# Encoding the imaginary state in four groups, and three matrix products per state in the interaction stage

## Chip, cores and metric

The kernel runs on the eight cores of one Trainium2 chip. Every core computes 128 of the 1024 rows of the batch with the same program; the cores do not exchange data. The metric is the device time in microseconds (us) of the slowest core. A core's engines are named as in the profile: PE (TensorE, with its weight loads as PEld), DVE (VectorE), ACT (ScalarE), POOL (GpSimd) and SP (SyncE, which here only issues transfers).

## What is computed

```python
def enc(W1, b1, g, be, W2, b2):                      # er: real part, ei: imaginary part
    h = gelu(layernorm(x @ W1.T + b1) * g + be)      # 2048 -> 2048
    return (h @ W2.T + b2).reshape(B, 4, 512)        # 2048 -> 4 states of 512
sr, si = enc(er...), enc(ei...)
qr, kr, vr = heads(sr @ Wq_r.T + ...), heads(sr @ Wk_r.T + ...), heads(sr @ Wv_r.T + ...)
qi, ki, vi = heads(si @ Wq_i.T + ...), heads(si @ Wk_i.T + ...), heads(si @ Wv_i.T + ...)
ar = qr.kr + qi.ki;  ai = qi.kr - qr.ki              # per head, state n against state m
w = softmax(sqrt(ar**2 + ai**2 + 1e-8) / 8)
attn_r = (w @ vr) @ Wo_r.T + bo_r;  attn_i = (w @ vi) @ Wo_i.T + bo_i
R = attn_r @ int_Wr[n].T - attn_i @ int_Wi[n].T      # a pair of 512x512 matrices for each state n
I = attn_r @ int_Wi[n].T + attn_i @ int_Wr[n].T
f = cos(phase between states i and j) * strength     # strength is gathered from tables
sup = sum_j f * (R, I); normalise; complex product with meas_M; amp = |.|
z = gelu(layernorm(amp @ post_W.T + post_b) ...)
y = relu(relu([z, x] @ W_top1 + b) @ W_top2 + b) @ W_top3
```

## The kernel before

**Chunks.** All matrices are in HBM as chunks of 1 MB (128 partitions by 2048 float32). SP streams them in the order in which they are used through `raw`, a ring of four buffers (L287 to L297). A chunk may be used in two ways. A *split* chunk is turned into a high half (`high`, L418, on ACT) and a low half (`low`, L1017, on DVE), both float32r, and PE then makes three matmuls where one would be needed: high by high, low by high, high by low (`three`, L664). The `raw` buffer of a split chunk is free again after `low`. A *plain* chunk is used by PE as float32 straight from `raw` (L683, L819), and its buffer is free only after the matmuls. The halves have a ring of three slots (`SLOTS`).

**Order of the work.** The order on every engine is written out by hand, with semaphores between the engines. PE goes through: layer 1 of both encoders and layer 2 of the real one (`layer`, L673); K and Q projections of the real states (`project`, L759, of kinds 0 and 1); layer 2 of the imaginary encoder, `layer(W2_I, ...)` at L803, 16 chunks of which every second one is plain, each chunk feeding all four states at once (banks 4 to 7); two of four quarters of the x part of the top layer (`top_x`, L786) around the transposes of the four states (`turn_states`); the sixteen projections of K and Q of the imaginary states (kinds 2 and 3) and V (kinds 4 and 5); the other two quarters of the top layer; the output projections (`product`), the transposes, and for each state n `state_real(n)` and `state_imag(n)` (L856, L868), four products of 512x512 in plain float32: two with W_r, two with W_i.

**Scores.** q·k products over heads are computed in units: a multiplication on DVE (L1058) and a reduction (L1061) for qi·ki, while POOL multiplies (qr+qi)·(kr-ki) (L359) and DVE reduces that too (L1071). Units of real with real are done during layer 2 of the imaginary encoder. The nine units of `SCORES` need the projections of kinds 2 and 3 and follow them (L1194 to L1217). `values` (L1183) multiplies the weights of softmax with V, three DVE instructions for each state and each of the real and imaginary parts, eight calls in all. `subtract` (L1231) forms R; ACT copies I out of its bank (`state_squares`, L562).

**The rest.** After the four states come the phases between states (DVE, POOL and PE in turn) and the measurement, whose sum M_r + M_i is made by one DVE addition (`m_sum`, L1343), from chunks that SP loads ahead into the ring of halves once that is free (`tail_w`, L301).

## Time and profile before

| | us |
|---|---|
| median of three runs | 499.33 |
| the three runs | 490.21, 499.33, 500.74 |
| the profiled execution | 492.28 |
| its span on the slowest core (core 5), first to last instruction | 490.5 |
| spans of the eight cores | 481.9 to 490.5 |

The span is what the trace shows; the execution's own time is 1.8 us longer. A busy engine is one with an instruction under way; waits for semaphores and issues of transfers do not count. The profile names the releaser of each wait, inferred from semaphore events. "PEclk" is the granted clock of TensorE as a share of full speed, 2.4 GHz.

### The profile page before, as it was taken

Reading aid. Unit: us, or ns where it says so; the run is one execution under the profiler, and the core shown is the slowest. Engines: PE = TensorE matmul, PEld = TensorE weight load, DVE = VectorE, ACT = ScalarE, POOL = GpSimd, SP = SyncE. Lnnn points to the kernel's source line nnn. Section 1 sums busy time; section 2 is a strip of 40 time slices with the busy share of each in tenths; the row PEclk is TensorE's granted clock in tenths of the full one; section 3 lists DMA queues with packets and bytes.
Section 4 is the critical chain, followed back from the end, with each engine's and each line's share of the span. In section 5 each row is a group of like instructions: output and inputs, shape, how many; then the busy total and the mean of one; then the engine's idle time right before and its main releaser. Section 6 shows DMA issues by size and latency. Waiting matters only on the chain.

```text
span 490.5 us, 4207 instructions; the slowest of 8 cores (481.9 to 490.5 us)
## 1 busy us (share of the span) xinstructions
PE 428.1 (87%) x1627; PEld 299.6 (61%) x1627; DVE 340.3 (69%) x289; ACT 222.9 (45%) x244; POOL 74.0 (15%) x46
## 2 busy tenths in 40 slices
PE   0688999899999999989899999736898999979887
PEld 0566666676766888646557788625556665434564
DVE  2558778968677774366648878999698228798552
ACT  2665566796666837513248246222214234220331
POOL 4000000032000000821000273410000003264000
PEclk9999999999999999998999999876898999988899
DMA  7999999999999990198899702204982042000000
GB/s 218 321 318 287 307 339 327 303 311 321 308 336 342 325 325 35 25 313 279 289 304 311 279 0 87 86 0 172 273 289 81 9 164 75 1 1 0 0 2 0
DMA packets 14027, 95.20 MB, mean 194 GB/s; under 512 B 1947, under 2 KB 2076, under 8 KB 2614
## 3 DMA queue, kind: packets, MB, share of 16 engines
q1 hardware_dynamic: 13878, 94.91, 59.3%
q8 instruction: 13, 0.21, 0.2%
q0 software_dynamic: 128, 0.01, 0.1%
q14 instruction: 8, 0.07, 0.1%
HBM read 94.91 MB, written 0.00 MB: 194 GB/s over the span
## 4 chain that ended last, share of the span: by engine, by line
PE 37%; DVE 24%; DMA 20%; ACT 10%; issue 6%; POOL 2%; SPq 0%; ACTq 0%; DVEq 0%; POOLq 0%
DMA raw<-w 20%; DVE w_lo L1015 8%; PE ps L819 7%; ACT w_hi L424 7%; PE ps L665 4%; PE ps L666 4%; PE ps L667 4%; DVE prod_v L1186 3%; PE ps L683 3%; PE ps L693 2%; PE ps L695 2%; PE ps L697 2%; PE ps L904 2%; DVE prod_v L1190 2%; PE ps L711 2%
## 5 line engine op out<-in xcount | busy, mean ns | idle before, releaser
L1015 DVE TENSOR_TENSOR w_lo<-raw,w_hi 128x2048 fp32r<-128x2048 f32 x66 | 155.2, 2356 | 80.6 <-ACT w_hi L424 80.4
L424 ACT ACTIVATE w_hi<-raw 128x2048 fp32r<-128x2048 f32 x66 | 126.5, 1917 | 96.8 <-DMA raw<-w 96.5
L693 PE MATMUL ps<-w_hi,x_hi 128*128 128x512 f32 x128 | 37.2, 413 | 23.6 <-DVE w_lo L1015 23.3
L819 PE MATMUL ps<-raw,a_t 128*128 128x512 f32 x128 | 56.1, 593 | 0.0
L359 POOL TENSOR_TENSOR prod_p<-q_r,k_r 128x1024 f32<-128x1024 f32 (+1 forms) x13 | 35.2, 2721 | 83.9 <-DVE q_r L1203 63.1
L693 PEld LDWEIGHTS ps<-w_hi,x_hi 128*128 128x128 f32 x128 | 23.4, 193 | 33.1 <-DVE w_lo L1015 28.9
L665 PE MATMUL ps<-w_hi,hs_hi 128*128 128x512 f32 x96 | 38.5, 401 | 3.4 <-DVE q_r L1203 2.6
L819 PEld LDWEIGHTS ps<-raw,a_t 128*128 128x128 f32 x128 | 24.0, 190 | 27.5 <-issue 27.2
L348 POOL TENSOR_TENSOR hs_lo<-row,hs_hi 128x512 fp32r<-128x512 f32 x8 | 12.5, 1563 | 181.8 <-ACT hs_hi L443 181.8
L666 PE MATMUL ps<-w_lo,hs_hi 128*128 128x512 f32 x96 | 38.1, 397 | 0.0
L667 PE MATMUL ps<-w_hi,hs_lo 128*128 128x512 f32 x96 | 38.0, 396 | 0.0
L693 PE MATMUL ps<-w_hi,hs_hi 128*128 128x512 f32 x96 | 30.5, 441 | 8.5 <-DVE w_lo L1015 8.3
L695 PE MATMUL ps<-w_lo,x_hi 128*128 128x512 f32 x128 | 35.2, 398 | 0.0
L697 PE MATMUL ps<-w_hi,x_lo 128*128 128x512 f32 x128 | 35.1, 397 | 0.0
L693 PEld LDWEIGHTS ps<-w_hi,hs_hi 128*128 128x128 f32 x96 | 17.2, 194 | 21.8 <-DVE w_lo L1015 17.5
L683 PE MATMUL ps<-raw,row 128*128 128x512 f32 x64 | 28.7, 592 | 0.0
L695 PEld LDWEIGHTS ps<-w_lo,x_hi 128*128 128x128 f32 x128 | 24.6, 192 | 5.5
L697 PEld LDWEIGHTS ps<-w_hi,x_lo 128*128 128x128 f32 x128 | 24.6, 192 | 5.3
L695 PE MATMUL ps<-w_lo,hs_hi 128*128 128x512 f32 x96 | 26.6, 401 | 0.0
L697 PE MATMUL ps<-w_hi,hs_lo 128*128 128x512 f32 x96 | 25.8, 390 | 0.0
L665 PEld LDWEIGHTS ps<-w_hi,hs_hi 128*128 128x128 f32 x96 | 18.4, 192 | 8.6 <-issue 3.5
L695 PEld LDWEIGHTS ps<-w_lo,hs_hi 128*128 128x128 f32 x96 | 18.6, 194 | 4.3
(212 smaller groups left out, 620.9 us busy)
## 6 DMA issues: line engine op xcount, KB each, us to landing
raw<-w SPq DMA_DIRECT2D x84, 1024.0 KB, 8.3
tail_w<-w SPq DMA_DIRECT2D x4, 1024.0 KB, 14.6
raw<-x SPq DMA_DIRECT2D x1, 1024.0 KB, 6.4
top_w<-top SPq DMA_DIRECT2D x1, 512.0 KB, 18.7
prow<-post_rows SPq DMA_DIRECT2D x1, 256.0 KB, 3.6
g_row<-post_rows SPq DMA_DIRECT2D x1, 256.0 KB, 3.9
be_row<-post_rows SPq DMA_DIRECT2D x1, 256.0 KB, 4.3
w3row<-w_row SPq DMA_DIRECT2D x1, 128.0 KB, 4.3
```

Of the source, the lines that this page charges most:

```text
L359: pool.tensor_tensor(prod_p[:, at:at + m1 - m0, :], a[:, n:n + 1, :].broadcast_to([P, m1 - m0, D]), b[:, m0:m1, :], ALU.mult)\
L424: act.activation(hi[:, 0:width(c)], raw[:, c % RAWS, 0:width(c)], ACT.Identity).then_inc(hi_done, 1)
L665: pe.matmul(out, lh, rh, start=start, stop=False)
L666: pe.matmul(out, lh, rl, start=False, stop=False)
L667: return pe.matmul(out, ll, rh, start=False, stop=stop)
L683: last = pe.matmul(bank(base + b), row[:, k // 4, P * (k % 4):P * (k % 4) + P], plain(c)[:, at[b]], start=k == 0, stop=False)
L693: pe.matmul(bank(base + b), a_hi[:, k, :], hi[:, at[b]], start=k == 0, stop=False)
L695: pe.matmul(bank(base + b), a_hi[:, k, :], lo[:, at[b]], start=False, stop=False)
L697: last = pe.matmul(bank(base + b), a_lo[:, k, :], hi[:, at[b]], start=False, stop=False)
L819: last = pe.matmul(out, a[:, k, :], wt[:, D * k:D * k + D], start=start and k == 0, stop=stop and k == KD - 1)
L1015: return dve.tensor_tensor(lo[:, at], raw[:, c % RAWS, at], hi[:, at].bitcast(F32), ALU.subtract)
L1186: link(dve.tensor_tensor(prod_v[:, :, :].rearrange("p m (h d) -> p (m h) d", d=HD), sm[:, 1, n, :, None].broadcast_to([P, N * HEADS, HD]), ...
```

## The change

1. **State groups.** Layer 2 of the imaginary encoder is cut by state rather than by row of the matrix: a chunk is now a 512x512 piece, `W2_I[n][j]`, for state n and quarter j of the hidden vector, gathered from HBM in rows of 2 KB (`source`). PE makes the four parts of state 0, then for n = 1, 2, 3 a group of: part 0 of state n, transposes of state n-1, part 1, one quarter of the top layer, projections of kinds 2 and 3 of state n-1, parts 2 and 3. Thirteen of the sixteen parts are plain and three are split (part 3 of states 0, 1 and 2). All four quarters of the top layer are in this stage and in one bank.
2. **Streaming order and slots.** `STREAM` gives the new order of the 24 chunks, with `K_I` and the first top quarter ahead. The split slot of a chunk is no longer its number modulo three: it is the slot whose chunk is used earliest (`slots`). The matrices of K and Q of the imaginary part hold two of the three slots until state 3 is projected, so the top quarters and the split parts follow each other through the third one.
3. **Scores.** The nine units become ten, grouped by the highest state that they need (`UNITS`), and those of states 0 to 2 are computed between the groups. Softmax is done in halves of two and two states (before: one and three). ACT takes the first V rows only when the units of state 2 are done (`early_units`).
4. **Three products.** For each state, PE makes attn_r by W_r, attn_i by W_i, and (attn_r + attn_i) by (W_r + W_i) (`state_sum`); DVE adds the transposed halves (`sum_parts`), forms R and the sum of the first two products (`subtract`, now two instructions) and I (`imaginary`). W_r + W_i is formed by a plain transfer of W_r and an accumulating transfer of W_i, issued by POOL (`add_second`). M_r + M_i is formed in the same way, in place of the DVE addition.

Cut to what the text speaks of (unchanged lines left out):

```diff
+STREAM = ["k_i", ("top", 0)] + [("w2", 0, j) for j in range(KD)] + ["q_i"]
+for n in (1, 2, 3):
+    STREAM += [("w2", n, 0), ("w2", n, 1), ("top", n)] + ["v_r"] * (n == 3) + [("w2", n, 2), ("w2", n, 3)]
+STREAM += ["v_i"]
...
+UNITS = (((0, 1, 0, 1),), ((0, 1, 1, 2), (1, 2, 0, 2)), ((0, 2, 2, 3), (2, 3, 0, 2), (2, 3, 2, 3)),
+         ((0, 2, 3, 4), (2, 3, 3, 4), (3, 4, 0, 2), (3, 4, 2, 4)))
...
+                if c == INT + 1:
+                    sp.wait_ge(w_used, used(V_I))
+                    for n in range(2):
+                        sp.dma_start(int_sum[n][:, :], w[INT + 2 * n - 1]).then_inc(sum_loaded[n], 16)
...
+                if c in (INT + 5, INT + 7):
+                    n = (c - 1 - INT) // 2
+                    sp.wait_ge(i_product, n - 1)
+                    sp.dma_start(int_sum[n - 2][:, :], w[INT + 2 * n - 1]).then_inc(sum_loaded[n - 2], 16)
...
+            def add_second(n):
+
+                pool.wait_ge(sum_loaded[n % 2], 16 * (n // 2) + 16)
+                pool.dma_start(int_sum[n % 2][:, :], w[INT + 2 * n], accum_op=ALU.add).then_inc(int_summed[n % 2], 16)
+
+            for n in range(3):
+                add_second(n)
             pool.wait_ge(wo_done, 2 * N)
             pool.wait_ge(u_done, 2)
             dot(0, 1, u_ri).then_inc(pair_pool, 1)
+            add_second(3)
+            pool.wait_ge(m_loaded, 16)
+            pool.dma_start(raw[:, M_SUM, :], w[MEAS], accum_op=ALU.add).then_inc(m_summed, 16)
...
+            for n in (0, 1, 2):
                 state_row(1, n)
+                state_split(n)
+                high(TOPX[n + 1])
+                high((W2_I[1][3], W2_I[2][3], V_R)[n])
+                row_out(2, n)
+                row_out(3, n)
...
+            act.wait_ge(early_units, 1)
+            row_out(4, 0)
+            state_split(3)
...
+            for n in (1, 2, 3):
+                state_part(n, 0)
+                turn_state(1, n - 1)
+                state_part(n, 1)
+                top_x(n)
+                project(2, n - 1)
+                project(3, n - 1)
+                state_part(n, 2)
+                state_part(n, 3)
+            project(4, 0)
+            turn_state(1, 3)
+            for i, n in STATES[STATES.index((4, 1)):]:
                 project(i, n)
...
-            def state_imag(n):
...
-                whole_square(bank(5), a_t[:, n % 2, 1], wi).then_inc(r_product, 1)
-                whole_square(bank(6), a_t[:, n % 2, 0], wi, start=False).then_inc(w_used, 1)
+            def state_sum(n):
+                if n:
+                    pe.wait_ge(i_done, n)
+                pe.wait_ge(a_summed, n + 1)
+                pe.wait_ge(int_summed[n % 2], 16 * (n // 2) + 16)
+                whole_square(bank(6), a_sum[:, n % 2], int_sum[n % 2]).then_inc(i_product, 1)
...
+            def imaginary(n):
+
+                dve.wait_ge(i_product, n + 1)
+                dve.wait_ge(dve_step, done[0])
+                dve.tensor_tensor(z_ri[1][:, n, :], bank(6), z_ri[1][:, n, :], ALU.subtract).then_inc(i_done, 1)
...
-            dve.tensor_tensor(m_sum[:, :], tail_w[0][:, :], tail_w[1][:, :], ALU.add).then_inc(m_summed, 1)
```

How the instructions move, at three places. First PE at the start of layer 2 of the imaginary encoder, before (L683 is a plain chunk, L693 to L697 the three passes of a split one):

```order
L671 MATMUL ps<-bias_t,sel 128x512
L683 MATMUL ps<-raw,row 128x512 x4
L693 MATMUL ps<-w_hi,hs_hi_65 128x512 x4
L695 MATMUL ps<-w_lo,hs_hi_65 128x512 x4
L697 MATMUL ps<-w_hi,hs_lo_66 128x512 x4
L683 MATMUL ps<-raw,row 128x512 x4
```

And PE of the changed kernel from the end of state 0 into the group of state 1 (L866 is a plain part, `v_i` holds the rows of the state to be transposed, `x_hi` and `x_lo` belong to the top quarter):

```order
L749 MATMUL ps<-bias_t,sel 128x512
L866 MATMUL ps<-raw,row 128x512 x4
L779 MATMUL ps<-ident,v_i 128x128 x4
L866 MATMUL ps<-raw,row 128x512 x4
L743 MATMUL ps<-w_hi,x_hi 128x512
L744 MATMUL ps<-w_lo,x_hi 128x512
L745 MATMUL ps<-w_hi,x_lo 128x512
```

The transposes of state 0 and a top quarter, which stood behind the whole layer, are now inside it, and eight projections follow in the same manner.

Second DVE of the changed kernel, the work between the projections of state 1 and those of state 2 (`hs_lo` and `w_lo` are the low halves, `k_r` and `q_r` the difference and the sum, `dots` the reduced scores):

```order
L1132 TENSOR_TENSOR hs_lo_66<-ps,hs_hi_65 128x512
L1104 TENSOR_TENSOR w_lo<-raw,w_hi 128x2048 x2
L1232 TENSOR_TENSOR k_r<-k_r,ps 128x512
L1236 TENSOR_TENSOR q_r<-q_r,ps 128x512
L1153 TENSOR_TENSOR v_r<-q_i,k_i 128x1024
L1143 TENSOR_REDUCE dots<-v_r 128x2x8
L1143 TENSOR_REDUCE dots<-prod_p 128x2x8
L1153 TENSOR_TENSOR v_r<-q_i,k_i 128x1024
L1143 TENSOR_REDUCE dots<-v_r 128x16
L1143 TENSOR_REDUCE dots<-prod_p 128x16
```

Before, every such unit stood behind the last chunk of the layer. The low half of a chunk now stands behind the units of the state before it, and the other way round.

Third PE at the products of state 0, before (L819) and then in the changed kernel (L910):

```order
L819 MATMUL ps<-raw,a_t 128x512 x2
L711 MATMUL ps<-ident,k_i 128x128 x4
L819 MATMUL ps<-raw,a_t 128x512 x6
L711 MATMUL ps<-ident,q_r 128x128 x4
L711 MATMUL ps<-ident,q_i 128x128 x4
L819 MATMUL ps<-raw,a_t 128x512 x8
```

```order
L910 MATMUL ps<-raw,a_t 128x512 x2
L779 MATMUL ps<-ident,first_rows 128x128 x4
L910 MATMUL ps<-raw,a_t 128x512 x6
L779 MATMUL ps<-ident,q_r 128x128 x4
L779 MATMUL ps<-ident,q_i 128x128 x4
L910 MATMUL ps<-int_sum_56,a_sum 128x512 x4
```

Eight matmuls of 128x512 became four, and they read the accumulated matrix `int_sum` and the added halves `a_sum`.

## Rows read from the trace of the kernel before

**Rows 1.** The cores view: the core that sets the time.

```profile
core 5: 490.5 us, clock 0.961
```

**Rows 2.** Windows by stage: us; busy (count) of PE, PEld, DVE, ACT, POOL; PEclk; DMA share; GB/s.

```profile
201.50:259.40 57.90, 53.09 (x165) 31.66 (x163) 34.99 (x20) 17.59 (x10) 11.73 (x5) 0.97 0.82 266
259.40:315.00 55.60, 52.38 (x236) 42.60 (x235) 48.19 (x52) 27.92 (x34) 18.01 (x7) 1.00 0.47 158
315.00:347.90 32.90, 19.48 (x59) 14.67 (x59) 27.07 (x30) 7.21 (x9) 5.65 (x2) 0.69 0.29 97
347.90:375.70 27.80, 25.61 (x95) 15.84 (x95) 27.18 (x23) 5.54 (x10) 0.00 (x0) 1.00 0.75 244
375.70:434.20 58.50, 58.49 (x181) 32.75 (x182) 33.81 (x39) 21.61 (x41) 11.72 (x6) 0.97 0.16 52
434.20:490.50 56.30, 45.76 (x154) 27.34 (x153) 34.00 (x50) 12.09 (x25) 9.02 (x5) 0.90 0.00 0
```

**Rows 3.** Waits: of PE in 201.5 to 259.4, then of DVE in 259 to 348.

```profile
PE ps L693 <- DVE w_lo L1015: 4.8, 4, 2.4
...
DVE ot_lo L1043 <- ACT ot_hi L452: 4.2, 1, 4.2
```

**Rows 4.** The chain that ended last, in order of time: start, us, what.

```profile
205.49 9.94 DMA raw<-w
...
224.41 3.43 PE ps L683 x8
...
228.76 0.91 PE ps L695 x4
...
340.11 0.77 PE ps L665
...
345.99 0.57 PE ps L711 x4
...
384.41 6.87 PE ps L819 x16
...
430.87 0.70 DVE k_r L1235
...
435.33 0.61 DVE zt L1239
```

**Rows 5.** Timeline of PE: the bias matmuls that end two neighbouring projections.

```profile
273.92 0.39 PE L671 MATMUL ps<-bias_t,sel 128*128 128x512 f32 x1
...
276.87 0.39 PE L671 MATMUL ps<-bias_t,sel 128*128 128x512 f32 x1
```

**Rows 6.** The costliest groups: the two halves of a split chunk, on DVE and ACT.

```profile
L1015 DVE TENSOR_TENSOR w_lo<-raw,w_hi 128x2048 fp32r<-128x2048 f32 x66 | 155.2, 2356 | 80.6 <-ACT w_hi L424 80.4
L424 ACT ACTIVATE w_hi<-raw 128x2048 fp32r<-128x2048 f32 x66 | 126.5, 1917 | 96.8 <-DMA raw<-w 96.5
```

**Rows 7.** Groups of DVE in 259.4 to 347.9, then its timeline at two calls of `values`.

```profile
L1058 DVE TENSOR_TENSOR prod_v<-q_i,k_i 128x1024 f32<-128x1024 f32 (+1 forms) x9 | 9.9, 1102 | 0.1
...
L1071 DVE TENSOR_REDUCE dots<-prod_p 128x16 f32<-128x1024 f32 (+1 forms) x9 | 9.9, 1096 | 4.0 <-POOL prod_p L359 4.0
...
352.20 2.29 DVE L1186 TENSOR_TENSOR prod_v<-sm,v_i 128x2048 f32<-128x2048 f32 x1
...
356.51 2.29 DVE L1186 TENSOR_TENSOR prod_v<-sm,v_r 128x2048 f32<-128x2048 f32 x1
```

**Rows 8.** Transfers: landing of `raw` in 180 to 300; POOL's queue and its issues.

```profile
DMA to landing us min/median/max: 5.8/8.3/10.6
...
q0 software_dynamic: 128, 0.01, 0.1%
...
strength<-tbl,ids_sb POOLq DMA_INDIRECT x4, 7.5
```

**Rows 9.** Timeline of POOL: the product of the states 0 and 1, first and last instruction.

```profile
407.83 1.27 POOL L382 TENSOR_TENSOR cc<-v_r 128x512 f32<-128x512 f32 x1 [87.02 <-DVE v_i L1260]
...
410.59 1.33 POOL L385 TENSOR_TENSOR cc<-cc,iw 128x512 f32<-128x512 f32 x1
```

More of the change, by code:

```diff
@@ L59, with slots @@
 RAWS, SLOTS = 4, 3
+M_SUM, TOPZ_RAW, TOP2_RAW = ((INT + i) % RAWS for i in (4, 5, 6))
 def is_plain(c):
-    return c >= INT or (W2_I[0] <= c <= W2_I[-1] and (c - W2_I[0]) % 2 == 0)
+    return c >= INT or (c in W2_I_FLAT and c not in [group[KD - 1] for group in W2_I[:3]])
 def splits(c):
     return sum(not is_plain(i) for i in range(c + 1))
-def ring(c):
-    return splits(c) - 2
-def ring_chunk(r):
-    return next(c for c in range(1, WO) if not is_plain(c) and ring(c) == r)
-def used(c):
-    return c if c < WO else c - 2
+USE = list(range(1, FIRST_W2_I))
+for n in range(N):
+    USE += [W2_I[n][0]] + ([TOPX[0], W2_I[0][1]] if n == 0 else [W2_I[n][1], TOPX[n]]) + [W2_I[n][2], W2_I[n][3]]
+USE += [K_I, Q_I, V_R, V_I]
+USE += list(range(INT, INT + 2 * N))
+def used(c):
+    return USE.index(c) + 1
+def slots():
+    last, table = [None] * SLOTS, {}
+    for c in range(1, WO):
+        if not is_plain(c):
+            s = min(range(SLOTS), key=lambda i: -1 if last[i] is None else used(last[i]))
+            table[c] = s, last[s]
+            last[s] = c
+    return table
+SLOT = slots()
 def width(c):
@@ L204, in build @@
         sm = place("sm", [P, 2, N, N * HEADS], F32)
-        mx = [place(f"mx{h}", [P, 2, (1, N - 1)[h] * HEADS], F32, d0 + 512 * h) for h in range(2)]
+        mx = [place(f"mx{h}", [P, 2, 2 * HEADS], F32, d0 + 512 * h) for h in range(2)]
         stats = place("stats", [P, 4, 6], F32, d0 + 256)
@@ L462, in rows_out @@
                     row_out(i, n)
-            for c in range(K_I):
-                if not is_plain(c):
-                    high(c)
+            for c in range(FIRST_W2_I):
+                high(c)
                 if c == RAWS + 2:
@@ L677, in layer @@
                     at = [slice(512 * b, 512 * b + 512) for b in range(4)]
-                    if is_plain(c):
-                        if before is not None:
-                            before(k)
-                        loaded(c)
-                        for b in range(4):
-                            last = pe.matmul(bank(base + b), row[:, k // 4, P * (k % 4):P * (k % 4) + P],
-                                             plain(c)[:, at[b]], start=k == 0, stop=False)
-                        assert k < KX - 1
-                        last.then_inc(w_used, 1)
-                        continue
                     ready(c)
@@ L881, in _ @@
                 turn_out(1, c)
-            state_imag(0)
+            state_sum(0)
             for c in range(2):
@@ L1128, in _ @@
-            dve.wait_ge(pr_done, 1)
-            dve.wait_ge(w_used, used(W2_I[-1]))
-            for n in (2, 3):
-                dve.tensor_copy(row[:, n, :], bank(4 + n)).then_inc(s_rows_dve, 1)
+            dve.wait_ge(w_used, used(W1[1][-1]))
+            for i in range(4):
+                row_stats(1, i)
+            layer_norm_scales(1, 4)
+            scales(1)
+            dve.wait_ge(turned, T_S[0] + N)
+            for i in range(4):
+                normalise(1, i)
             low(K_I)
-            for n in range(N):
+            low(TOPX[0])
@@ new lines, in _, with difference @@
+            dve.wait_ge(qkv_rows, state_at(1, N - 1))
+            score_real(0, 0)
+            score_real(1, 0)
+            low(W2_I[0][3])
+            low(Q_I)
+            score_real(0, 2)
+            score_real(1, 2)
+            dve.wait_ge(dve_step, done[0])
+            dve.wait_ge(pool_read, halves[0])
+            def difference(n):
+                dve.wait_ge(qkv_rows, state_at(2, n))
+                dve.tensor_tensor(k_[0][:, n, :], k_[0][:, n, :], bank(QKV_BANK[2] + n), ALU.subtract).then_inc(k_diff, 1)
@@ L1218, in _ @@
-            added(1, 1)
-            dve.wait_ge(pool_read, halves[0])
-            dve.sem_inc(scores_done, 1)
-            low(TOPX[3])
+            for n in (0, 1):
+                state_low(n)
+                low(TOPX[n + 1])
+                low(W2_I[n + 1][3])
+                difference(n)
+                total(n)
+                for unit in UNITS[n]:
+                    score_unit(unit, v_[0])
+            state_low(2)
+            low(TOPX[3])
+            low(V_R)
+            difference(2)
@@ new lines, in _ @@
+            total(2)
+            score_unit(UNITS[2][0], v_[0])
+            score_unit(UNITS[2][1], v_[0])
+            score_unit(UNITS[2][2], v_[0])
+            dve.wait_ge(dve_step, done[0])
+            dve.sem_inc(early_units, 1)
+            state_low(3)
+            low(V_I)
+            difference(3)
+            total(3)
+            dve.wait_ge(w_used, used(W2_I[3][3]))
+            score_unit(UNITS[3][0])
+            added(0, 0)
+            score_unit(UNITS[3][1])
+            maxima(0)
@@ L1320, in _ @@
             subtract(1)
+            imaginary(1)
             square_sum(1)
             zeros(1)
+            sum_parts(2)
             units(1)
```

419 lines of the change are left out of this document (217 added, 202 removed).

## The prediction, made before the changed kernel was run

> **What bounds the kernel now.** I read the cores view first: core 5 sets the time with a span of 490.5 us [rows 1]. The profiled execution took 492.3 us, so 1.8 us lie outside the span. It is near the lower end of the three timed runs (490.2 to 500.7, median 499.3); my number is for an execution like the profiled one. Then I cut the span by stage [rows 2]:
>
> - 201.5 to 259.4, layer 2 of the imaginary encoder: PE is busy 53.1 of 57.9 us, DVE only 35.0. PE waits 4.8 us for low halves [rows 3], behind them a late chunk: the ring stood full until PE had used its first plain chunk, then the next split one took 9.9 us to come [rows 4].
> - 259.4 to 315, projections: PE 52.4 of 55.6 and DVE 48.2 of 55.6 are both nearly full.
> - 315 to 347.9, scores and softmax: PE has 19.5 us of work and a granted clock of 0.69; DVE is busy 27.1 and has 4.2 us of one wait [rows 3]. DVE sets the pace.
> - 347.9 to 375.7, six calls of `values`: DVE 27.2 of 27.8. It is the bound.
> - 375.7 to 434.2, output projections and state products: PE is busy without a gap, DVE 33.8 of 58.5.
> - 434.2 to the end, 56.3 us in which DVE, POOL, PE and ACT take turns.
>
> So score work that is moved ahead of 259.4 leaves a full DVE for an idle one, and matmuls saved after 375.7 are on the path. The question is what the groups and the third product cost in return.
>
> **Part 1, the groups (201.5 to the start of the six `values`).** PE's units of work: a plain chunk 3.43 us, a split one three passes of 0.91, 2.73 us [rows 4]; a projection with its bias 276.87 - 273.92 = 2.95 us [rows 5]. Up to the last projection of kind 3, the changed PE has 13 plain parts (44.6), 3 split ones with a bias (8.9), 4 top quarters (11.1 with the bias), 8 projections of kinds 2 and 3 and two of kind 4 (29.5), and the transposes (1.7): 95.8 us, so 297.3 without a wait. Five chunks more are plain: 5 x 0.70 = 3.5 us more on PE, in exchange for 5 x (2.36 + 1.92) us on DVE and ACT [rows 6].
>
> Waits: (a) The top quarter of the first group is streamed when PE has used the third part of state 0 (201.5 + 13.2 = 214.7), behind another chunk. The least landing was 5.8 us [rows 8], a second chunk comes 3.4 later; with halves of 1.92 and 2.36 it is ready at 228.1. PE is there at 225.0: 3.1 us. (b) In the groups of states 2 and 3 the quarter's high half stands on ACT behind the eviction of the transposed state, so it cannot start before 3.43 (part 0) + 0.44 (transpose) + 0.6 us; with its halves it is ready 8.9 us after the start of the group, where PE wants it after 7.3: 1.6 us each, 3.1 together. The next chunks are plain or have time. (c) The units of state 2 start when its projections are evicted and take 11 us with POOL's latency; then ACT may evict V and the state that `project(2, 3)` needs. PE waits 1.3 us. In all 7.5 us, against 4.8 before: the last projection of kind 3 ends at 305.
>
> DVE then has: low half of V_i and sum and difference (done at 308.6, since the slot of V_i is free only after `project(2, 3)`), four units, of which three take 3.6 us each (three instructions of 1.2) and one 2.0 [rows 7]: 12.8; two calls of `values` at 356.51 - 352.20 = 4.3 us [rows 7]: 8.6; two low halves of W_o, 4.7; two of the attention output, 1.4; small instructions of the softmax, about 5. Sum 32.5. Waits, by the nearest rows: one for POOL's first product and one for Exp behind a high half (2 us each, my estimate), one for the first output projection, which runs at the lower clock, 5.9 us from 340.11 to 345.99 [rows 4], so that DVE stands some 4.5 us as it did before (4.2 us [rows 3]), and one for the Exp of the second half, which now stands behind ACT's transposed product (1 us). 308.6 + 32.5 + 9.5 = 350.6: the six `values` start 2.7 us *later* than at 347.9. That is the result of this part: the work moved ahead is bought with waits of PE and by scores of state 3 that are as late as ever. Bounds: if PE never waited, 7.5 us sooner; if each top chunk landed after 10.6 us, the largest of the landings, instead of 5.8 [rows 8], three times 4.8 = 14.4 us later.
>
> **Part 2, `values` and the state products.** Before, the third output projection starts 27.8 us after the six `values` start. Now it needs only five of them (21.5) and `sum_parts` 0.7, two pairs of low halves 2.0, `subtract` and `imaginary` 2.1: 26.3 us, 1.5 less. Then PE: `state_imag` of 6.87 us [rows 4] becomes `state_sum` of 3.43, for four states; that of state 0 lies beside `values` and gives nothing, the other three give 10.3. One of them is half lost: ACT makes the squares and roots of state 0 ahead of the transposed products of state 1, and these squares now wait for all `values`; `state_real(1)` starts 2.0 us later than PE could. From start of `values` to the end of the last product: 86.3 before, 86.3 - 1.5 - 10.3 + 2.0 = 76.5 now.
>
> At the end there are three more additions on the path: `subtract(3)` has two instructions (+0.7), `imaginary(3)` (0.7) comes between the last product and ACT's square, and, since `imaginary(2)` waits for `state_sum(2)`, DVE gets to `subtract(3)` 2.7 us after its product (before at once, 430.87 being 3.4 us ahead of PE's end at 434.2 [rows 2, 4]). The sum of squares of state 3 started 1.1 us after PE's end (435.33 [rows 4]) and will start 4.5 after it: +3.4. The removed `m_sum` filled a gap there and gives nothing of itself.
>
> **Part 3, the accumulating transfers.** The trace has none: POOL's queue moved 0.01 MB, and its nearest row is the gather, 7.5 us to landing [rows 8]. Below, a chunk needs what a plain one does, 5.8; above I take four times that, 23 us. The transfer that matters is the one of state 3: POOL issues it after the product of states 0 and 1, which ended at 411.9 [rows 9], 22.3 us ahead of PE's last product; two `state_sum` in between are shorter by 3.4 each, and the last of them, itself 3.4 long, is the one that wants it. So 22.3 - 6.9 - 3.4 = 12.0 us are free, and I cost it at nothing; at 23 us it costs 11.0. Those of states 0 to 2 have over 25 us. The ten more MB fall where DMA is idle: its share was 0.16 and 0.00 in the last two stages [rows 2].
>
> The Trainium skill speaks against this place twice. "SBUF — State Buffer", in the note on DVE blocking DMA under "SBUF: two separate sides", says that the descriptors of a transfer issued from GpSimd are written by GpSimd through a port pair that DVE can hold. "Collectives: The Full Stack", section "The bandwidth ceiling", says that a reduction in flight is slower because it reads two sources, about half the rate of a copy. By these the transfer would take up to 11.6 us (twice 5.8, an estimate from the page's factor and the row) and more beside a busy DVE, so the 12.0 us could just be used up; no run here shows it yet.
>
> **Sum.** Start of `values` +2.7, from there to the end of the products -9.8, after them +3.4: -3.7 us. Span 486.8, execution 488.6; I say 488.
>
> **Rivals.** (1) *The groups run at PE's rate.* The ring then refills earlier than I think and the waits (a) to (c) vanish. For it: landing and halves miss PE's time by 1.6 to 3.1 us only. Against: ACT's order is fixed, and (b) follows from it. -3.7 - 7.5 = -11.2: 481. (2) *Top chunks come late*, which makes it slower: in each group the one free split slot and the in-order stream put landing, high half, low half and PE in series. From a landing of 5.8 on each us counts three times; at 10.6 it is +14.4, together +10.7: 503. For it: the median landing is 8.3, and twelve plain chunks now come in 2 KB rows. Against: the long landings belong to several chunks in flight, and DMA has room, 5 chunks in some 24 us. It is slower than no change from a landing of 7.1 on. (3) *The accumulated W_r + W_i of state 3 is late*: 0 to 11 us; half, 5.5, gives 494, and the whole 499. For it: the trace has no such transfer, and the gather of almost no data took 7.5 us. Against: 12.0 us of cover. The two rules above speak for it. (4) *The saved matmuls give nothing*, because DVE, with 2.1 us more for each state, sets the pace after 375.7: then the 10.3 us are lost and it takes 499. Against: DVE has 33.8 us of work in 58.5, and gains 6.3 and loses 4.
>
> **Chances.** My forecast (some us around 488) 0.42; rival 1 0.31, nearly all of it beyond 2%; rival 2 0.12, nearly all of it slower beyond 2%; rivals 3 and 4 0.15, nearly all within. 2% is 10 us here, about what a measurement of this kernel can tell from no change. So faster 0.31, same 0.57, slower 0.12. The range of 474 to 501 takes in rival 1 with better clocks, rivals 3 and 4 whole, and most of rival 2.
>
> **What would show it.** Right: DVE starts the six `values` at 348 to 354; the waits of PE inside the groups are for low halves of top quarters, under 10 us in all; after the third output projection PE runs without a gap but for some 2 us ahead of `state_real(1)`, and has 12 matmuls of 0.86 us a state; the tail from PE's last product is 3 us longer. Wrong: PE waits for `int_summed`, that is `state_sum` stands behind a POOL transfer (part 3); `values` start before 345 (rival 1) or after 358 (rival 2); DVE has no gaps in the last PE stage (rival 4).

## The result, and the profile after

The changed kernel took 503.4 us (median of ten runs, 495.8 to 508.7) beside 491.6 for the kernel before on the same chip. In eight of its thirteen executions, the profiled one among them, two or four cores had a lower granted clock than the rest (here cores 4 and 5, 0.91 against 0.96), so all ratios compare the other executions (median 496.1 us), and of the profiled one I read core 2 and leave cores 4 and 5 out of the means. The changed kernel is 1.2% slower (ratio 1.0121, 95% interval 1.0088 to 1.0155), where I had forecast 3.7 us less.

The cores view of the changed kernel, beside [rows 1]:

```profile
core 2: 492.7 us, clock 0.958
...
core 5: 502.3 us, clock 0.908
```

I cut the span at three points that the timeline shows on every core: S, PE's first plain part of the imaginary states; T, the third call of `values`, which opens the run of six; E, the end of PE's last state product. The windows view of core 2 (columns as in [rows 2]), before, with a cut at the last `q_r` sum too:

```profile
199.40:311.60 112.20, 105.30 (x400) 74.25 (x399) 82.89 (x72) 45.67 (x43) 29.79 (x12) 0.98 0.65 215
311.60:343.80 32.20, 18.79 (x59) 14.05 (x59) 27.59 (x30) 7.21 (x9) 5.63 (x2) 0.73 0.29 102
343.80:430.10 86.30, 84.06 (x276) 48.58 (x277) 61.01 (x61) 27.15 (x51) 11.72 (x6) 0.98 0.35 113
430.10:483.60 53.50, 41.41 (x155) 25.13 (x153) 33.93 (x50) 12.09 (x25) 9.03 (x5) 1.00 0.00 0
```

and after, the first rows being state 0 and the group of state 1:

```profile
202.10:218.30 16.20, 16.18 (x50) 9.06 (x48) 14.16 (x8) 4.42 (x3) 13.46 (x4) 1.00 0.43 136
218.30:247.90 29.60, 24.66 (x80) 15.75 (x81) 16.10 (x15) 6.22 (x6) 1.59 (x1) 0.94 0.72 229
...
312.20:357.30 45.10, 30.38 (x122) 22.56 (x121) 36.37 (x47) 16.48 (x22) 11.19 (x6) 0.85 0.70 210
357.30:438.70 81.40, 67.99 (x212) 39.48 (x211) 65.31 (x70) 23.68 (x45) 12.23 (x9) 0.87 0.59 173
438.70:492.70 54.00, 43.04 (x155) 25.78 (x153) 33.28 (x49) 11.63 (x24) 8.90 (x5) 0.97 0.00 1
```

The last `q_r` sum starts 110.1 us after S, before 112.2: the groups win 2 us up to there. From it to T it takes 45.1 us against 32.2: 12.9 us are lost, with DVE busy 36.4 of 45.1. From T to E it is 81.4 against 86.3.

The three stretches of every profiled run, each a mean over the eight cores (six for the changed kernel), with the ratio of the times beside the kernel before (the runs of the experiments below stand here too):

| kernel | S to T | T to E | E to end | T to end | ratio (95%) |
|---|---|---|---|---|---|
| before | 144.5 | 85.7 | 54.9 | 140.6 | 1 |
| after | 155.2 | 77.8 | 56.3 | 134.1 | 1.0121 (1.0088 to 1.0155) |
| groups_only | 155.5 | 84.9 | 55.0 | 139.9 | 1.0241 (1.0214 to 1.0267) |
| products_only | 143.3 | 79.1 | 58.1 | 137.2 | 0.9930 (0.9908 to 0.9952) |
| early_transfer | 155.2 | 75.1 | 61.6 | 136.7 | 1.0078 (1.0049 to 1.0108) |
| early_low | 151.0 | 77.3 | 57.9 | 135.3 | 1.0017 (0.9996 to 1.0039) |
| held_products | 148.1 | 77.0 | 57.6 | 134.6 | 0.9948 (0.9907 to 0.9988) |
| products_early | 144.4 | 77.6 | 58.8 | 136.4 | 0.9955 (0.9908 to 1.0001) |
| warm_tail | 155.6 | 75.0 | 58.8 | 133.7 | 1.0089 (1.0050 to 1.0129) |
| combined | 147.8 | 75.0 | 59.1 | 134.1 | 0.9951 (0.9923 to 0.9980) |
| before_low | 141.6 | 85.9 | 54.5 | 140.4 | 0.9911 (0.9872 to 0.9949) |
| products_low | 140.9 | 80.9 | 57.2 | 138.1 | 0.9856 (0.9811 to 0.9901) |
| products_low_held | 141.5 | 81.3 | 57.0 | 138.3 | 0.9888 (0.9847 to 0.9928) |
| no_part_sums | 148.1 | 74.4 | 58.6 | 132.9 | 0.9877 (0.9834 to 0.9920) |
| held_first | 147.8 | 77.3 | 57.4 | 134.7 | 0.9897 (0.9789 to 1.0004) |
| top_first | 146.5 | 78.0 | 56.8 | 134.8 | 0.9930 (0.9853 to 1.0006) |

Row two less row one: S to T +10.7 us (forecast +2.7), T to end -6.5 (forecast -9.8 and +3.4, that is -6.4). The loss is in the first stretch alone, so that is where I looked.

PE's waits of the changed kernel, core 2, 202 to 440 us (us in all, times, longest):

```profile
PE ps L743 <- DVE ot_lo L1132: 14.1, 3, 9.7
PE ps L743 <- DVE w_lo L1104: 6.8, 3, 4.1
...
PE ps L910 <- DMA int_sum<-w: 4.2, 1, 4.2
```

Three things to follow: a wait of 9.7 us for the low half of an attention output (before, on this core, PE stood 2.3 us ahead of the same product), one of 4.1 us for the low half of a top quarter, and one of 4.2 us for an accumulated sum, which I had costed at nothing.

The first, in the timelines of ACT, DVE and PE on that core:

```profile
332.20 0.60 ACT L522 ACTIVATE ot_hi<-ps 128x512 fp32r<-128x512 f32 x1 [2.22 <-PE ps L779]
346.97 0.60 ACT L522 ACTIVATE ot_hi<-ps 128x512 fp32r<-128x512 f32 x1 [14.18 <-PE ps L779]
```
```profile
333.30 1.22 DVE L1153 TENSOR_TENSOR prod_v<-q_i,k_i 128x1024 f32<-128x1024 f32 x1
...
336.81 2.28 DVE L1289 TENSOR_TENSOR prod_v<-sm,v_i 128x2048 f32<-128x2048 f32 x1
...
341.11 0.69 DVE L1132 TENSOR_TENSOR ot_lo<-ps,ot_hi 128x512 fp32r<-128x512 f32 x1
...
347.60 0.69 DVE L1132 TENSOR_TENSOR ot_lo<-ps,ot_hi 128x512 fp32r<-128x512 f32 x1 [3.60 <-ACT ot_hi L522]
```
```profile
341.91 0.77 PE L743 MATMUL ps<-wo_hi,ot_hi 128*128 128x512 f32 x1 [9.75 <-DVE ot_lo L1132]
342.47 0.63 PE L744 MATMUL ps<-wo_lo,ot_hi 128*128 128x512 f32 x1
...
346.34 0.60 PE L779 MATMUL ps<-ident,q_i 128*128 128x128 f32 x4
```

The high half is there at 332.8. DVE makes a score unit and the imaginary values first and comes to the low half at 341.1. So PE stands 9.75 us, and since PE then takes the whole product (341.9 to 346.3, its matmuls taking 0.63 us at first and 0.39 at the end) before the transpose of the imaginary output, DVE stands 3.6 us for the second high half.

The second, DVE and POOL of the same core at the first half of the softmax:

```profile
316.30 1.22 DVE L1143 TENSOR_REDUCE dots<-prod_p 128x16 f32<-128x1024 f32 x1 [1.03 <-POOL prod_p L418]
317.63 2.45 DVE L1249 TENSOR_TENSOR sm<-dots 128x64 f32<-128x64 f32 x1
320.00 0.21 DVE L1250 TENSOR_TENSOR sm<-dots 128x64 f32<-128x64 f32 x1
...
323.26 2.33 DVE L1275 TENSOR_TENSOR sm<-sm,mx 128x64 f32<-128x64 f32 x1
```
```profile
313.01 6.99 POOL L418 TENSOR_TENSOR prod_p<-q_r,k_r 128x1024 f32<-128x1024 f32 x3 [13.92 <-DVE q_r L1236]
323.12 2.39 POOL L418 TENSOR_TENSOR prod_p<-q_r,k_r 128x1024 f32<-128x1024 f32 x1 [3.13 <-DVE dots L1143]
```

Two operations on 64 elements a partition take 2.45 and 2.33 us; the next one, the same in form, takes 0.21. Each long one ends with a product of POOL: 320.0 and 325.5.

### The profile page after: what moved, and what is told of

Its sections match the earlier page's. It is cut to its first block, busy times and chain, and to the rows that moved or that the text cites. A ratio compares the mean times of both kernels' runs of the same rounds, so it can differ in the third digit from the quotient of the medians.

```text
span 502.3 us, 4084 instructions; the slowest of 8 cores (485.5 to 502.3 us)
## 1 busy us (share of the span) xinstructions
PE 432.1 (86%) x1575; PEld 304.7 (61%) x1575; DVE 336.1 (67%) x295; ACT 211.9 (42%) x234; POOL 73.6 (15%) x49
## 4 chain that ended last, share of the span: by engine, by line
PE 43%; DVE 25%; DMA 17%; ACT 9%; issue 3%; POOL 3%; SPq 0%; ACTq 0%; POOLq 0%; DVEq 0%
DMA raw<-w 14%; DVE w_lo L1104 7%; PE ps L743 6%; PE ps L744 5%; PE ps L745 5%; ACT w_hi L492 5%; PE ps L910 5%; PE ps L761 4%; PE ps L765 4%; PE ps L763 4%; DVE prod_v L1289 3%; PE ps L866 3%; DMA int_sum<-w 3%; DVE dots L1143 2%; POOL prod_p L418 2%
## 5 line engine op out<-in xcount | busy, mean ns | idle before, releaser
L1104 DVE TENSOR_TENSOR w_lo<-raw,w_hi 128x2048 fp32r<-128x2048 f32 x61 | 142.5, 2340 | 79.1 <-ACT w_hi L492 79.0
L866 PE MATMUL ps<-raw,row 128*128 128x512 f32 x104 | 51.2, 643 | 0.0
L745 PE MATMUL ps<-w_hi,hs_lo 128*128 128x512 f32 x108 | 44.0, 408 | 0.0
L744 PE MATMUL ps<-w_lo,hs_hi 128*128 128x512 f32 x108 | 44.0, 408 | 0.0
L763 PE MATMUL ps<-w_lo,x_hi 128*128 128x512 f32 x128 | 36.4, 409 | 0.0
L866 PEld LDWEIGHTS ps<-raw,row 128*128 128x128 f32 x104 | 21.0, 205 | 23.0 <-issue 22.0
L743 PE MATMUL ps<-wo_hi,ot_hi 128*128 128x512 f32 x32 | 15.7, 491 | 15.8 <-DVE ot_lo L1132 15.8
L910 PE MATMUL ps<-raw,a_t 128*128 128x512 f32 x64 | 28.4, 594 | 0.6 <-issue 0.6
L743 PEld LDWEIGHTS ps<-w_hi,hs_hi 128*128 128x128 f32 x108 | 21.8, 202 | 6.0 <-issue 1.8
L745 PEld LDWEIGHTS ps<-w_hi,hs_lo 128*128 128x128 f32 x108 | 21.7, 201 | 4.4
L910 PEld LDWEIGHTS ps<-raw,a_t 128*128 128x128 f32 x64 | 12.0, 190 | 14.5 <-issue 14.3
```

The source lines that it names most:

```text
L743: pe.matmul(out, lh, rh, start=start, stop=False)
L744: pe.matmul(out, lh, rl, start=False, stop=False)
L745: return pe.matmul(out, ll, rh, start=False, stop=stop)
L763: pe.matmul(bank(base + b), a_hi[:, k, :], lo[:, at[b]], start=False, stop=False)
L866: last = pe.matmul(out, row[:, j, P * k:P * k + P], plain(c)[:, D * k:D * k + D], start=j == 0 and k == 0, stop=False)
L910: last = pe.matmul(out, a[:, k, :], wt[:, D * k:D * k + D], start=start and k == 0, stop=stop and k == KD - 1)
```

## The experiments

**The change in two halves.** groups_only is the change with the interaction of before: four products a state, `m_sum` by DVE. products_only is the kernel before with the three products, the accumulating transfers and the last matrices in `raw`:

```
 groups_only, from the changed kernel          products_only, from the kernel before
-state_sum(n)      [1 product, int_sum]        -state_imag(n)     [2 products]
+state_imag(n)     [2 products]                +state_sum(n)      [1 product, int_sum]
-sum_parts, imaginary, add_second              +sum_parts, imaginary, add_second
+m_sum             [by DVE]                    -m_sum             [by DVE]
                                               +sp.wait_ge(w_used, used(TOPX[3]))  [now ahead of int_sum's loads]
```

> The change without its three products: state groups, the new order of projections and scores, the new halves of the softmax; the interaction with four products a state, m_sum by DVE, as before. Theory 1: from the start of the imaginary states to the third values 154 to 156 us against 142 to 146, from there to the last product 85 or 86 as before, the tail as before; the time 8 to 11 us over before, ratio 1.016 to 1.023. Rival (the groups are harmless, and the loss comes from the transfers): ratio 0.998 to 1.004.

> The kernel before with the second and third part of the change alone: three products a state, the sums of matrices by accumulating transfers, the last matrices in raw; the projections stay in the order of before (the two late top chunks and the DVE add to top_part too). Theory 1 (the groups cost what the change lost, the three products give what was predicted): from the third values to the last product 76 to 78 us on a core that waits for no sum, against 85; the tail 2 to 4 us longer; the time 3 to 7 us under before, ratio 0.985 to 0.994. Rival (the accumulating transfers cost more than the matmuls give): PE waits several us for int_sum in more than one state, ratio 1.00 or over.

Measured: 1.0241 and 0.9930. S to T is 155.5 us with the groups and 143.3 without, T to end 139.9 and 137.2. So the groups alone lose 2.4%, and the products alone gain 0.7%; the two sum to +1.7%, the change lies at +1.2%. The rival that the transfers bring the loss has fallen.

**The fourth accumulating transfer, issued earlier.**

```
+            add_second(3)
             pool.wait_ge(wo_done, 2 * N)
             pool.wait_ge(u_done, 2)
             dot(0, 1, u_ri).then_inc(pair_pool, 1)
-            add_second(3)
```

> The changed kernel with one move: GpSimd issues the fourth accumulating transfer before the dot of states 0 and 1 and not behind it, so the transfer is issued some 6 to 8 us earlier. Theory 1 (the sum of state 3 comes late because its issue stands behind GpSimd's product): PE's wait for it (0 to 4.2 us by core) goes, the slowest core gains 1 to 3 us of the changed kernel, ratio to before 1.006 to 1.010. Rival (the transfer is slow by contention with the other loads of that time and lands as late, or the wait hides behind DVE): ratio 1.012 as the changed kernel.

T to E became 74.8 to 75.4 us on all eight cores (74.9 to 81.4 before the move), so the wait did come from the issue behind POOL's product. But the gain is given back behind E: 61.6 us to the end instead of 56.3. The ratio, 1.0078, lies beside the changed kernel's with overlapping intervals. In the changed kernel itself, too, the cores whose PE waited 2.1 to 4.2 us for the sum (0, 1, 2, 5) took 133.2 to 135.5 us from T to end, the others 132.8 to 133.4.

Where it went, in windows of core 3 of this kernel, from E on:

```profile
428.60:434.60 6.00, 1.73 (x5) 0.42 (x3) 5.30 (x5) 1.26 (x2) 4.03 (x3) 0.88 0.51 105
434.60:440.60 6.00, 3.09 (x4) 1.51 (x5) 5.84 (x6) 1.36 (x2) 1.71 (x2) 0.50 0.00 0
...
446.60:491.60 45.00, 38.26 (x137) 25.54 (x135) 21.84 (x37) 9.68 (x21) 4.33 (x2) 0.84 0.00 1
```

DVE is full (5.3 and 5.8 of 6 us) and PE waits for it, 7.2 us for `wj` (the weights between states, which DVE makes) against 3.2 before on this core. The granted clock falls to 0.50, the lower level of 1.2 GHz, and is 0.84 on the mean of the last 45 us. On core 1, where it came back to 1.00, E to end is 58.3 us; here it is 63.0.

**Matmuls without use in that wait.**

```
+            keep_warm(0, 24)
             pe.wait_ge(w_part, 1)
```

> The changed kernel with the early transfer, and 24 matmuls without use, the kernel's own kind for that, into a free bank while PE waits 7.2 us for DVE's weights behind the last product. There the granted clock of cores fell to 0.50 and stood at 0.81 for the rest of the tail on some of them (63 us from the last product to the end, against 58 on a core at 1.00). Theory 1 (idle PE loses the clock, and the tail pays): 55 to 58 us on every core, ratio to before 1.000 to 1.004 against 1.0078. Rival (DVE's serial work sets the tail, the clock is a bystander, or it falls by another cause): ratio 1.006 to 1.010.

In its profile E to end is 58.2 to 59.3 us on every core; none has the 62 to 63 of the run before. Core 3 again:

```profile
428.60:434.60 6.00, 6.00 (x25) 4.27 (x24) 5.30 (x5) 1.27 (x2) 4.03 (x3) 1.00 0.40 113
434.60:440.60 6.00, 4.19 (x10) 1.99 (x9) 5.86 (x6) 1.35 (x2) 1.83 (x2) 0.79 0.01 3
...
446.60:486.80 40.20, 32.33 (x134) 21.45 (x132) 20.78 (x36) 9.68 (x21) 4.33 (x2) 0.99 0.00 1
```

The times don't confirm it: 1.0089 against 1.0078, intervals overlapping. What the clock of the tail is worth over many runs stays open.

**The low half of the first output, made earlier.** In the kernel of the change:

```
             score_unit(UNITS[3][2])
+            split_low(S_O[0], 0, ot_hi[:, 0], ot_lo[:, 0])
             dve.wait_ge(qkv_rows, state_at(5, N - 1))
             values(1, 0)
...
-            split_low(S_O[0], 0, ot_hi[:, 0], ot_lo[:, 0])
             low(WO + 1)
```

> The changed kernel with one move: DVE makes the low half of the turned real output of state 0 ahead of the imaginary values of state 0 and not behind them, its high half is there some 4 us earlier. Theory 1 (the first product stood on the chain into the third values, since the transpose of the imaginary output is queued behind it on PE): the product starts 6 to 9 us earlier, DVE's idle of 3.6 us for the second high half goes, the third values start 3 to 5 us earlier, ratio to before 1.003 to 1.007. Rival (DVE's own work sets the start of the third values): it starts at most 1 us earlier, ratio 1.010 to 1.014.

S to T 151.0 us against 155.2, as theory 1 had it; the ratio, 1.0017, is a little below its range. The low half now stands at 334.35 on core 2, and the second one at 341.46 finds its high half ready:

```profile
334.35 0.68 DVE L1132 TENSOR_TENSOR ot_lo<-ps,ot_hi 128x512 fp32r<-128x512 f32 x1
...
341.46 0.68 DVE L1132 TENSOR_TENSOR ot_lo<-ps,ot_hi 128x512 fp32r<-128x512 f32 x1
```

**GpSimd's products, held back.** On top of that move:

```
-                for unit in units_of:
+                for i, unit in enumerate(units_of):
+                    if (n, i) == (3, 2):
+                        pool.wait_ge(mag_in, 1)
+                    if (n, i) == (3, 3):
+                        pool.wait_ge(lo_done, splits(WO))
                     score_product(*unit)
```

> The kernel with the early low half, and two of GpSimd's products of the last state's scores held back: the third until DVE's magnitudes' input is ready, the fourth until DVE has made the low half of the first output matrix. In the profile of the early low half two small DVE operations beside these products took 2.45 and 2.34 us, and 0.22 where GpSimd was idle, and each ended with GpSimd's product. Theory 1 (DVE's operation waits until GpSimd's instruction ends): both take 0.2 to 0.3 us, the third values start 3 to 4.5 us earlier (147 to 148.5 us after the state start, against 151), ratio to before 0.992 to 0.996 against 1.0017. Rival (the small operations wait for something else, or the held products come late for DVE): 0 to 1 us, ratio 0.999 to 1.004.

S to T 148.1 us, ratio 0.9948. The two operations in its timeline (core 2), and POOL's products:

```profile
317.63 0.23 DVE L1253 TENSOR_TENSOR sm<-dots 128x64 f32<-128x64 f32 x1
...
318.82 0.69 DVE L1157 TENSOR_TENSOR prod_v<-q_i,k_i 128x512 f32<-128x512 f32 x1
...
321.04 0.82 DVE L1279 TENSOR_TENSOR sm<-sm,mx 128x64 f32<-128x64 f32 x1
...
329.98 1.22 DVE L1157 TENSOR_TENSOR prod_v<-q_i,k_i 128x1024 f32<-128x1024 f32 x1
```
```profile
318.98 2.79 POOL L418 TENSOR_TENSOR prod_p<-q_r,k_r 128x1024 f32<-128x1024 f32 x1 [1.46 <-DVE sm L1259]
330.14 3.26 POOL L418 TENSOR_TENSOR prod_p<-q_r,k_r 128x1024 f32<-128x1024 f32 x1 [8.37 <-DVE wo_lo L1108]
```

2.45 became 0.23; 2.33 became 0.82, still ending with POOL's product at 321.8. The rows show the other side too: a product of POOL that starts 0.16 us behind a product of DVE takes 2.8 and 3.3 us, where the one alone with the small operation took 2.39; DVE's keeps its 0.69 and 1.22. DVE's reductions, with one input, are not stretched. That is the rule of the Trainium skill, "SBUF — State Buffer", section "SBUF: two separate sides": a DVE operation with two inputs in SBUF and a GpSimd operation that reads SBUF take the port pair they share as a lock, for the whole instruction, and the one that starts first has it. The trace agrees, with 2.2 us lost on an operation of 0.2.

**The three products with the early transfer.**

```
+            add_second(3)      [ahead of dot(0, 1) in products_only]
```

> The three products alone on the order of before, with the fourth accumulating transfer issued ahead of GpSimd's dot of states 0 and 1. Theory 1: PE's wait for the last sum goes, from the third values to the last product 75 or 76 us against 77 to 82. The tail then takes as long as the DVE work behind it sets: 58 to 63 us, so 1 to 2 us are left, ratio to before 0.989 to 0.993. Rival (all of it is given back behind): 0.993 to 0.996.

0.9955 (0.9908 to 1.0001): no gain over 0.9930. T to E is 77.3 to 79.0 us, not 75 or 76, and E to end 58.8; the wait for the sum is gone on six cores, and is 3.0 us on core 2 and 1.1 on core 5 (the slowest core from T to E takes 79.0 instead of 81.7). The tail took what was won.

**The four moves together**, and the same **without the four additions of parts**:

```
 combined:     early_low + held_products + early_transfer + keep_warm(0, 24)
 no_part_sums: combined, and
-            sum_parts(0) ... sum_parts(3)
-            whole_square(bank(6), a_sum[:, n % 2], int_sum[n % 2])
+            whole_square(bank(6), a_t[:, n % 2, 0], int_sum[n % 2])
```

> The changed kernel with the four moves together: early low half, held products, early transfer, matmuls without use in PE's wait. Theory 1 (each takes a loss of its own): 1.0121 less 0.010 for the low half, 0.008 for the held products, 0.004 for the transfer and 0.004 to 0.008 for the clock, ratio to before 0.982 to 0.990. Rival (the moves hide one another, since DVE is serial through both places): 0.991 to 0.998.

> The kernel with the four moves on the state groups (0.9951), with the four additions of real and imaginary part left out: the third product takes the real part alone, so the imaginary output lacks that term. DVE has four operations of 0.7 us less between the third values and the weights; PE's work is unchanged. Theory 1 (DVE, not PE and not the transfers, sets the time from the third values to the end, so PE's wait for a sum of matrices costs nothing and the 10 us of matmuls gave 6): from the third values to the end 131 to 132 us against 134, ratio 0.988 to 0.991. Rival (PE sets it): 134, ratio 0.994 to 0.996.

combined gave 0.9951, as held_products alone: the two moves behind T add nothing that can be measured, and the rival's range holds it (0.991 to 0.998). Its windows on core 2 fit that, from 401.6 to the `wj` that PE waits for:

```profile
401.60:440.70 39.10, 37.30 (x107) 19.19 (x106) 37.42 (x42) 10.87 (x23) 15.58 (x11) 1.00 0.57 145
```

DVE has 37.4 us of work in 39.1, so little could be won there by PE or the transfers (PE's 37.3 hold the 24 matmuls without use). Without the additions T to end is 132.9 us against 134.1: 1.2 us of the 2.8 that they take, between the two theories. The ratio says more, 0.9877 against 0.9951, which is 3.6 us and lies at theory 1, so the size stays open. Two of the four stood behind waits of 2.5 and 2.1 us for the turned product, where leaving them out gives nothing.

**The early low half in the order of before**, with four products and with three:

```
             low(WO)
+            split_low(S_O[0], 0, ot_hi[:, 0], ot_lo[:, 0])
             dve.wait_ge(qkv_rows, state_at(5, N - 1))
             values(1, 0)
```

> The kernel before with one move, the one that helped the changed kernel: DVE makes the low half of the first turned output ahead of the imaginary values of state 0. Theory 1 (in the order of before, too, the first product stands on the way to the third values: PE idles for it and the transpose of the imaginary output is queued behind it): the third values start 3 to 4 us earlier (140 to 141 us after the state start, against 142 to 146), ratio 0.991 to 0.995. So the move is no gain that belongs to the groups. Rival (only the groups exposed the product): ratio 0.998 to 1.002.

> The three products alone on the order of before, with the early low half. Theory 1 (front and interaction add up): 140 to 141 us from the state start to the third values, 134 to 138 us from there to the end, ratio to before 0.983 to 0.989, the fastest kernel so far. Rival (DVE, serial behind the third values, gives the earlier start back): 0.991 to 0.995.

0.9911 and 0.9856, both as theory 1 said: 141.6 and 140.9 us from S to T. The fault was in the kernel before, smaller; there, too, PE and DVE lost 3 us to it. products_low has the lowest ratio of the study, 1.4% under before. It has no state groups.

**GpSimd held back in the order of before.**

```
+                if u == 6:
+                    pool.wait_ge(weights_done, 1)
+                if u == 8:
+                    pool.wait_ge(o_real, 1)
                 score_product(q[0], k_[0], n, m0, m1)
```

> The kernel of the three products with the early low half, and two of GpSimd's score products held back: the seventh until the first weights are done, the ninth until the first output row is made. In the order of before they stretched a low half from 2.3 to 3.35 us and the first values' product from 2.3 to 3.3 us; DVE then waits some 0.4 us for each. Theory 1 (DVE's instruction stands still until GpSimd's ends): 1 to 1.5 us less than without the hold, ratio 0.981 to 0.987. Rival (the held products come too late): 0 or 1 us more than without.

0.9888 against 0.9856, S to T 141.5 against 140.9, with overlapping intervals; from the last `q_r` sum to T it is 29.3 us in both. So nothing is won, and that is the rival's answer. The low half and the values' product took 2.28 us again, but DVE then waited 1.0 us for each held product, which came alone behind a product of DVE's and took 3.3 us.

**Where the state groups lose.** Two runs for the wait of the second top quarter, both on held_products:

```
 held_first                                       top_first
+ if (m, n) == (2, 2):                           -("w2", n, 0), ("w2", n, 1), ("top", n)
+     pool.wait_ge(lo_done, splits(Q_I))         +("w2", n, 0), ("top", n), ("w2", n, 1)
  score_product(n, n + 1, m, m + 2)
```

> The kernel with the early low half and the held products, and GpSimd's third score product of the real part held back too, until DVE has made the low half of the imaginary Q matrix. Theory A (the two low halves beside GpSimd's products took 6.7 us instead of 4.5, which freed a raw buffer 2 us late and so made the second top quarter late): the two low halves take 4.5 us, PE's wait in the second group falls from 4.0 to 4.8 us to about 2, the third values start 1.5 to 2.5 us earlier (146 us after the state start, against 148), ratio to before 0.989 to 0.993. Rival (the chunk's place in the stream sets it): 148 us, ratio 0.994 to 0.997.

> The kernel with the early low half and the held products, and in the groups of states 1 to 3 the top quarter stands in the stream ahead of the state's second chunk and not behind it; the order on PE, ACT and DVE is the same. Theory B (the quarter comes one chunk too late for its two halves): it lands 3 to 4 us earlier, PE's wait for its low half in the second group falls from 4.0 to 4.8 us to under 1.5, and the second chunk, plain, is waited for at most 1 us; the third values start 2 to 4 us earlier, ratio 0.986 to 0.991. Rival (the free buffer, not the place in the stream, sets the landing, or the wait moves to the second chunk): 148 us, ratio 0.994 to 0.997.

held_first made the two low halves 4.5 us instead of 6.7, but PE's wait stayed (3.3 to 5.1 us) and S to T too (147.8): theory A has fallen. Its ratio, 0.9897, has an interval too wide (0.9789 to 1.0004) to say anything. top_first, PE's waits in 200 to 310 us, core 3; above them the same of held_products:

```profile
PE ps L747 <- DVE w_lo L1108: 7.3, 3, 4.5
```
```profile
PE ps L747 <- DVE w_lo L1108: 3.1, 3, 1.4
PE ps L870 <- DMA raw<-w: 2.8, 1, 2.8
```

The low half's wait is gone and the next chunk is waited for instead: S to T 146.5, 1.6 us won of the 2 to 4 expected, ratio 0.9930 with an interval too wide to tell it from 0.9948. So it isn't the place of one chunk alone: that points to the stream as a whole being behind there. The windows of PE in the changed kernel, core 2 (us, PE busy, PEclk, DMA share, GB/s):

```profile
203.00:207.00 4.00, 4.00 (x14) 1.00 0.09 16
...
211.00:215.00 4.00, 4.00 (x12) 1.00 0.19 44
215.00:219.00 4.00, 3.33 (x15) 1.00 0.98 289
219.00:223.00 4.00, 4.00 (x12) 1.00 1.02 263
```

And what SP, which issues the transfers, waits for there, 200 to 232 us:

```profile
SPq L344 <- PE ps L866: 25.8, 5, 9.7
SPq L344 <- DVE w_lo L1104: 6.3, 2, 3.6
```

DMA has next to nothing to do while PE works off the plain chunks that hold `raw` (SP waits 25.8 us for them, five times), and is full when they come free. In those stretches the transfer issued in 205 to 210 us landed after 4.9 us, the two of 215 to 218 after 9.4 and the next after 11.0 and 10.6.

## Why the prediction was wrong

- **Part 1, start of `values` +2.7 us: the step that failed.** It was +10.7. The parts, on the means: the last projection of kind 3 and its sum were to be done 107.1 us after S and are 109.9 (+2.8); from there the sum of 32.5 us of DVE and 9.5 of waits, 42.0, is 45.3 (+3.3); and I took S to T of before from core 5, 146.4, where the mean is 144.5 (+1.9).
- **The 32.5 us of DVE work: the term that was mis-sized.** On core 2, 45.1 us less the waits of 7.7 is 37.4. Of these 4.9 us more, 0.6 is the last `q_r` sum itself and 4.3 are the two small operations beside POOL's products, which I had counted among "about 5" of small instructions. held_products shows it: 3.0 us.
- **The 9.5 us of waits.** They were 7.7. I had counted the stand at the first output projection as given (4.5 us, it was 3.6). early_low shows that it was one instruction's place: 4.2 us of S to T.
- **Waits (a) to (c), 7.5 us.** On core 2 they were 8.1. (a), forecast at 3.1 in the group of state 1, was 4.1, with 0.9 for chunks beside it. (b) is 1.4 for each of the two groups, forecast 1.6. (c) was 0.4 us, forecast 1.3. But the group of state 1 took 29.6 us and not 25.4, and 1.9 of that are the waits. Another 1.6 is what I hadn't priced: behind the wait the granted clock was lower (0.65 in 231 to 235 us), and the top quarter took 4.3 us (231.07 to 235.40) where I had 2.7. Its first and last matmul and the next one:

```profile
231.07 0.50 PE L743 MATMUL ps<-w_hi,x_hi 128*128 128x512 f32 x1 [4.09 <-DVE w_lo L1104]
...
234.97 0.63 PE L745 MATMUL ps<-w_hi,x_lo 128*128 128x512 f32 x1
235.40 0.52 PE L743 MATMUL ps<-w_hi,hs_hi 128*128 128x512 f32 x1
```

- **Rival 2** (top chunks come late) had its sign, `values` at 358 us or later, on two of the six cores (358.9 and 358.6), and its 503 us is near the median. Both are chance: its mechanism gave about 1 us more than forecast for (a), in one group. What top_first and the DMA windows point to is the stream as the source of (a); I haven't tried another order of release.
- **Rival 1** (groups run at PE's rate) is refuted: the waits stayed.
- **Part 2, -9.8 and +3.4: right in sum**, -6.5 for -6.4. Where the wait for a sum was under 1 us, T to E was 74.9 to 75.7 us (forecast 76.5). The three products gave 5.8 us from T to the end on the groups and 3.4 in the order of before; why less there I haven't tested.
- **Part 3, the transfers at nothing: wrong in the wait, nearly right in the cost.** The fourth sum was issued at 417.1 on core 2, wanted at 429.2 and there at about 433.3: the cover of 12.0 us was right (12.1) and the landing was 16.1, within the bounds of 5.8 and 23 that I had set from [rows 8]. The issues view of this core, 330 to 450 us:

```profile
int_sum<-w POOLq DMA_DIRECT2D x4, 1024.0 KB, 12.9
...
int_sum<-w SPq DMA_DIRECT2D x2, 1024.0 KB, 5.3
```

The waits of 2 to 4 us cost 1.3 us from T to the end on the mean of the cores that had them, which fits DVE as the bound behind them. The estimate of 11.6 us, from the factor for a reduction in the Trainium skill, "Collectives: The Full Stack", section "The bandwidth ceiling", was near the median of 12.9, and the cover was used up. Whether DVE's hold on GpSimd's port pair had a share in the 16.1 us no run here shows.
- **Rival 4** (DVE sets the pace behind T) was half right: DVE is nearly full from about 401 us on (37.4 of 39.1 us in combined), which fits the cheap wait for the transfer and the little that early_transfer brought. But the saved matmuls did give time.

What is left with both moves: S to T 148.1 us with groups against 140.9 without. The last `q_r` sum stands 1.6 us earlier with the groups, and from it to T they take 38.1 us against 29.3. Behind that sum the groups have four score units and the first half's softmax, the order of before two units; two units are 5.7 us (one of 3.6 and one of 2.0). That is argued from the rows and not tried.

## What to carry over

Work that is moved ahead on one engine helps if what stands behind the *last* input of that stage gets less; here the groups brought the last Q sum 2 to 3 us forward and put twice the score units and a softmax behind it, which explains the loss by the rows and not by a run of its own. In a stage that one engine sets, look for the instruction whose input has long been ready and that others wait for: one low half in another place was worth 1.0% in the changed kernel and 0.9% in the one before, within the noise as much as the three products (0.7%). And when two engines share a stage, price an operation by what runs beside it, not by its own row.

## What the runs showed of the hardware

- A DVE operation of 0.22 us took 2.45 and 2.33 us when a two-input product of GpSimd had started before it; GpSimd's product of 2.4 us took 2.8 and 3.3 when DVE's two-input product had started first. Reductions of DVE ran beside both at their 1.22 us.
- A transfer of 1 MB that adds into SBUF, issued from GpSimd, landed after 8.0 to 16.1 us on core 2; a plain one of the same size from SyncE into the same buffer after 4.8 and 5.9.
- When PE had less to do ahead of a wait of 7.2 us, the granted clock fell to 0.50 in it on some cores, and on seven of eight its mean to the end was 0.84 to 0.94; on core 1 it came back to 1.00. The time from E to the end was 63.0 us on core 3 (0.84) and 58.3 on core 1. The measured times of the two kernels neither confirm nor refute that this costs anything.
